# Extra products on TensorE in the last two graphs of a four-layer graph network

**Trace summary.** The page is one execution under the profiler, slowest core; times in us unless marked ns, Lnnn a source line. Parts: engine busy times, 40 slices in busy tenths (PEclk is TensorE's granted clock), DMA queues, the critical chain, the costliest instruction groups (busy, mean ns, idle before and its releaser), DMA issues.

```text
span 986.1 us, 20384 instructions
## 1 busy us (share of the span) xinstructions
PE 933.9 (95%) x6904; PEld 889.7 (90%) x6904; DVE 789.4 (80%) x2973; ACT 686.0 (70%) x1410; POOL 675.3 (68%) x713
## 2 busy tenths in 40 slices
PE   6678999999999999999999999999999999999873
PEld 5568999999999999999999999999999999999872
DVE  3666788888888888888888888888888888888754
ACT  2256678777777777777777777777777777777631
POOL 1245787777777877777778777777787777777641
PEclk9799999999999999999999999999999999999986
DMA  8111212132222112222222212222212123111100
GB/s 250 33 49 60 60 49 49 50 71 67 68 71 60 59 48 51 71 71 65 71 69 51 60 38 71 65 71 71 71 49 66 32 70 88 38 49 38 29 11 22
DMA packets 72408, 59.95 MB, mean 61 GB/s; under 512 B 15600, under 2 KB 71920, under 8 KB 72304
## 3 DMA queue, kind: packets, MB, share of 16 engines
q1 hardware_dynamic: 72304, 58.65, 21.4%
HBM read 50.21 MB, written 8.42 MB: 59 GB/s over the span
## 4 chain that ended last, share of the span: by engine, by line
PE 91%; DVE 5%; ACT 2%; issue 1%; POOL 1%; DMA 0%; SPq 0%; POOLq 0%; DVEq 0%; ACTq 0%
PE ps L1082 46%; PE ps L1089 23%; PE ps L1071 14%; PE ps L1180 3%; PE ps L1173 1%; PE ps L1168 1%; PE ps L1095 1%; PE ps L1269 1%; PE ps L1207 1%; DMA cols<-in_bkey 0%; DVE sm L757 0%; DVE wk_lo L723 0%; ACT X L457 0%; DVE Y L772 0%; ACT RA L452 0%
## 5 line engine op out<-in xcount | busy, mean ns | idle before, releaser
L353 POOL TENSOR_TENSOR sm<-sm,minus_half 128x2 f32<-128x2 f32 x128 | 100.5, 785 | 113.1 <-DVE sm L768 111.6
L1082 PE MATMUL ps<-Y,RB 128*128 128x258 f32 x768 | 111.9, 289 | 9.1 <-DVE Y L772 5.8
L457 ACT ACTIVATE X<-Z,sm 128x256 f32<-128x256 f32 x190 | 103.7, 597 | 17.0 <-DVE Z L1009 10.5
L1082 PEld LDWEIGHTS ps<-Y,RB 128*128 128x128 f32 x768 | 99.4, 192 | 10.3 <-DVE Y L772 6.5
L757 DVE BATCH_NORM_STATS2 sm<-Z 128x6 f32<-128x256 f32 x256 | 95.7, 416 | 2.3
L349 POOL TENSOR_TENSOR RB<-E,RB 128x512 fp32r<-128x512 f32 x64 | 82.9, 1296 | 6.5 <-ACT RB L452 6.3
L1071 PE MATMUL ps<-wk_hi,RA 128*128 128x512 f32 x256 | 85.6, 396 | 0.2 <-DVE Y L772 0.2
L349 POOL TENSOR_TENSOR RL<-R,RH 128x1024 fp32r<-128x1024 f32 (+1 forms) x32 | 75.6, 2361 | 2.3 <-ACT RH L452 2.3
L452 ACT ACTIVATE Y<-ps 128x512 fp32r<-128x512 f32 x96 | 57.5, 599 | 26.2 <-DVE K L898 24.5
L1082 PE MATMUL ps<-RA,RB 128*128 128x256 f32 x512 | 71.6, 282 | 4.3 <-ACT RB L485 3.1
L349 POOL TENSOR_TENSOR RB<-U,RB 128x512 fp32r<-128x512 f32 x32 | 41.6, 1299 | 49.2 <-ACT RB L452 49.2
(11 more groups left out here) (197 smaller groups left out, 3235.2 us busy)
## 6 DMA issues: line engine op xcount, KB each, us to landing
A<-in_adjT SPq DMA_DIRECT2D x96, 256.0 KB, 3.4
xT<-in_xT SPq DMA_DIRECT2D x32, 256.0 KB, 2.7
x<-in_x SPq DMA_DIRECT2D x32, 256.0 KB, 3.0
out_x<-O SPq DMA_DIRECT2D x32, 256.0 KB, 2.2
w_bc<-deg_rows SPq DMA_DIRECT2D x32, 128.0 KB, 4.4
st_w<-in_W2T SPq DMA_DIRECT2D x1, 512.0 KB, 6.0
st_w<-in_W1T SPq DMA_DIRECT2D x1, 512.0 KB, 6.0
deg_rows<-sm SPq DMA_DIRECT2D x32, 1.0 KB
```

Source lines behind the costliest of these rows:

```text
L353: pool.tensor_tensor(rstd(l, g), veps(l, g), minus_half[:, :], ALU.pow).then_inc(s["rs" + l], 1)
L457: last = act.activation(dst[:, t, :], src[:, t, :], ACT.Identity, bias=nbias(l, g)[:, t:t + 1], scale=rstd(l, g)[:, t:t + 1])
L1082: pe.matmul(out, lhs(i, k, a), rhs(i, k, b), start=(i % per_bank == 0 and k == 0 and m == 0), stop=False)
```

**Timings so far.**

| | us |
|---|---|
| three runs | 990.14, 989.82, 986.1 |
| median | 989.82 |
| profiled execution, its own time | 987.89 |
| profiled execution, span | 986.1 |

**Computes.**

```python
x = _layernorm(x + _L0_gnn_ref(...))   # attention: adj * exp(q k^T), row-normalised, times the values
x = _layernorm(x + _L1_gnn_ref(...))   # three powers of a row-normalised transition matrix
x = _layernorm(x + _L2_gnn_ref(...))   # two hypergraph convolutions, relu and layer norm between them
x = _layernorm(x + _L3_gnn_ref(...))   # mean over neighbours beside the node itself, then a linear map

def _L3_gnn_ref(x, adj, W):
    deg = jnp.sum(adj, axis=-1, keepdims=True)
    agg = jnp.einsum('bij,bjf->bif', adj, x) / jnp.maximum(deg, EPS)
    cat = jnp.concatenate([x, agg], axis=2)
    return jax.nn.relu(jnp.einsum('bnf,of->bno', cat, W))
```

**Change tried.** A helper `busy` multiplies two constant tiles, a 128x128 piece of `v_hi` by 256 of its columns, into the unused bank `count` times. It waits for nothing, and nothing reads what it writes. It is called in nine places of the ticks 33, 34 and 35, with 96 products in all: 7 + 11 + 4 + 11 in tick 33, 6 + 8 + 34 + 5 in tick 34, and 10 in tick 35.

```diff
+            def busy(out, count):
+                for _ in range(count):
+                    pe.matmul(out, v_hi[:, 0, 0:P], v_hi[:, 0, 0:D], start=True, stop=True)
...
                 run(y2, 1)
+                if k == 34:
+                    busy(bank(0, 1)[:, 0], 6)
+                if k == 35:
+                    busy(bank(0, 1)[:, 0], 10)
                 run(ag, 4)
                 run(siT, 1)
                 run(uT, 2)
                 if k == 0:
                     pe.wait_ge(p_done, 3)
                 run(t, 0)
+                if k == 34:
+                    busy(bank(0, 1)[:, 0], 8)
                 run(u2, 3)
...
+                if k == 33:
+                    busy(bank(0, 1)[:, 0], 7)
                 run(h, 2)
+                if k == 33:
+                    busy(bank(0, 1)[:, 0], 11)
+                if k == 34:
+                    busy(bank(0, 1)[:, 0], 34)
                 run(x3T, 3)
...
+                if k == 33:
+                    busy(bank(0, 1)[:, 0], 4)
+                if k == 34:
+                    busy(bank(0, 1)[:, 0], 5)
                 run(yab, 3)
                 run(z2, 1)
                 run(gram, 0)
+                if k == 33:
+                    busy(bank(0, 1)[:, 0], 11)
                 run(y, 2)
```

**After the run.** The kernel needs nearly the same time, 0.35% less.

| | before | with the change |
|---|---|---|
| median of 14 runs each (us) | 988.41 | 985.14 |
| lowest and highest (us) | 984.79, 990.14 | 981.84, 986.57 |
| profiled execution: its time, span (us) | 987.89, 986.1 | 986.57, 984.7 |

The ratio is 0.9965, with a 95% interval of 0.9948 to 0.9982: the kernel is faster by 3.27 us between the medians, and that is less than 0.5%. With eleven more runs of the kernel before, its median is 988.41 us, where the three of the prediction had 989.82 us. The runs of either kernel lie up to about 5 us apart. The two spans differ by 1.4 us only, because in this execution the ticks up to 32, which the change doesn't touch, took 1.82 us longer: graph 29's aggregation, the first product of tick 33, starts at 937.90 us, against 936.08 us before.

What follows compares the result with a forecast made beforehand. The prediction took the end to be bound by TensorE's products alternating with other engines, its clock falling after idle stretches. Gains of 2.2, 0.45, 1.0 and 0.5 us, less 0.1, plus 0.5 for runs, off 989.8: 985.5 us, range 982.0 to 989.3.

Steps and rivals of the forecast that it cites:

- constant products in the waits would hold the clock: Last two graphs: 96 small added products, most fitting into TensorE's idle time, hold the granted clock; together 4 us gained.
- The half microsecond added for runs whose clock falls oftener: Whole kernel: 0.5 us more gain, beyond the 4 us, for runs whose clock fell oftener.
- Last graph's projection: Graph 31's layer-3 projection: falls from 3.78 + 1.17 to 1.85 + 0.92 us, a gain of 2.2 us.
- Its transposes: Graph 31's layer-3 transposes: fall from 1.11 to about 0.66 us, a gain of 0.45 us.
- Its aggregation: Graph 31's layer-3 aggregation: 1.53 us for eight of twelve products, falls by about 1.0 us.
- The projection of the graph ahead of it (graph 30), and the eleven products added behind that: Graph 30's projection: 4.61 to 2.77 us, 1.8 less; eleven products behind it cost 1.3, so 0.5 remains.
- The eight products ahead of the last graph's second graph product: Ahead of graph 31's second graph product: eight added products outlast their gap, costing perhaps 0.1 us.
- The prediction's way to a slower kernel: Clock falls anyway: the 34 overrun by 2 us, the eleven cost 2 us, about 994 us; slower given 0.07.

**Why the prediction was right, and what was mis-sized.**

**Main cause.** With the change the kernel takes 985.14 us where it took 988.41 (ratio 0.9965, interval 0.9948 to 0.9982), because TensorE's granted clock is 1.00 through the last graph's layer 3 and no longer 0.50 in most of it. Before, TensorE waited 5.06 us ahead of that layer's transposes; at their start the clock was 0.50, the level of 1.2 GHz, and it stayed there nearly to the end of the projection; in the aggregation, behind a wait of 1.90 us, it fell from 1.00 to 0.50 again. Nothing else was in flight to hide it. The last leg, from the last graph's second graph product to the last normalisation, took 20.78 us before, 20.77 in another execution, 17.74 with the change, and 17.76 with only three of its nine groups: the 34 products ahead of the transposes, the 5 ahead of the projection, the 10 ahead of the aggregation. The three stages account for it: 3.02 of the 3.04 us. Without the 34 the leg took 19.48, and in ten timed runs no gain was left to measure (ratio 0.9997, 0.9981 to 1.0013); with the 34 alone, 19.61.

**The forecast of the mechanism.** The forecast that constant products in the waits would hold the clock was right; the net gain was put at 4 us in the trace and measured 3.27. The predicted 985.5 us lies 0.36 us from the median, but part of that is luck. It lies 4.3 us below the median of three runs, 989.82 us; fourteen runs give 988.41 and a gain of 3.27, so the forecast gain was too large by a third, and the start that was 1.4 us too high made up for it. The half microsecond added for runs whose clock falls oftener isn't borne out, though among runs that lie up to 5 us apart it couldn't have been seen. (The terms as stated, 4 and 0.5 us off 989.8, give 985.3 and not 985.5.)

**The terms.**
- Last graph's projection: forecast 2.2 us, measured 1.89 (4.95 to 3.06). Full-speed products were priced from a tick in which they follow others without a pause (1.85 us for eight); behind a wait they take longer, and the eight took 2.12, with 0.35 us from the first one's start to the second's and 0.23 between the others.
- Its transposes: forecast 0.45 us, measured 0.45 (1.11 to 0.66).
- Its aggregation: forecast 1.0 us, measured 0.68 (2.41 to 1.73). The same slip: twelve products at 0.12 us each are 1.44 us, and behind a wait they take 1.73. Nor were they at 0.50 throughout before: the first eight, which started at 1.00, gave 0.29 us (1.53 to 1.24), the last four 0.39 (0.88 to 0.49).
- The projection of the graph ahead of it (graph 30), and the eleven products added behind that: forecast 0.5 us net, measured 0.26. The projection fell from 4.61 to 3.04 us, and 1.31 us of the 1.57 went to the eleven, which stand on the path. Left out, they gave back 1.18 us.
- The eight products ahead of the last graph's second graph product: forecast 0.1 us lost, measured 0.03, from the start of graph 30's aggregation to VectorE's first step (4.15 us before, 4.18 after). With it the stretch ahead of the last leg gains 0.23 us.

**The other side.** The prediction's way to a slower kernel, the 34 running at half speed past the end of their gap, didn't happen: they took 4.2 us at the full clock and left 0.99 us idle. Its arithmetic holds, though: with 68 in their place the transposes waited for them and the last leg grew by 2.85 us, nearly all that the change gives there.

**What each group is worth.** The groups of the last graph were worth more together than apart: beside the 17.76 us of the three, leaving out the 5 and the 10 made the last leg 1.85 us longer, and leaving the 34 out of all nine groups 1.74 us longer, where the three together give 3.04. Each loss comes from one execution, and in both the clock had come back later in tick 33 than in the executions with the full gain: the eight products behind graph 29's aggregation took 1.71 us, against 0.94 to 1.01. With 68 for the 34 they took 1.71 as well, and the clock held all the same; how often it would fall without the 5 and the 10 isn't shown. The groups ahead of the last leg, the eleven among them, give 0.23 us against an execution in which the clock fell in graph 30's projection. In one execution without them the clock held there by itself, and the first leg (from graph 30's second graph product to the last graph's) was 18.78 us, shorter than the 19.97 with them. On average they may well cost more than they give; the timed runs, which lie up to about 5 us apart, can't tell.

**What to carry to other kernels.**

Where a pipeline runs empty and TensorE works alone behind waits of several microseconds, read the granted clock of each stretch before blaming the products: spare products in the wait can hold the full clock. Here 34 in a gap of 5.06 us did so with 5 and 10 more in the next two gaps, and the 34 alone, in the one execution seen, did not hold it to the end. Size them by the idle time in the timeline, leave some of it free (0.99 us of 5.06 here), and put none ahead of a product whose operands are already there: eleven such products cost 1.2 us, and 34 too many cost 2.85 us. Price the products that gain by a case in which they too come behind a wait, not by a full pipeline: eight took 2.12 us here, and 1.85 there.

**What was not expected of the hardware.**

The clock doesn't follow the last idle stretch alone. With the 34 but without the five, the clock was 1.00 through an idle 0.99 us, the transposes, an idle 0.69 us and the first microsecond of the projection, and then fell to 0.50 while products were running one behind the other. And the same instructions don't always meet the same clock: ahead of graph 30's projection TensorE idled for 1.06, about 1.5 and 0.69 us; the clock fell during that projection in three executions without added products there (early products 3.46, 3.46 and 3.48 us) and held in a fourth (2.10 us). In the fourth the clock had come back later in tick 33, where the eight products behind graph 29's aggregation took 1.71 us, against 0.94 or 0.95 in the three; whether that decided it isn't shown. The Trainium skill, TensorE: Matmul & The Clock Gate, section "What's actually happening", says that the gate's observation isn't restarted by a kernel, so that the moment of a switch varies from run to run; the four executions agree with it, 3.46 against 2.10 us.
